# A six-sublayer decoder: transposed systems and decay tables in PSUM, and 30 context tiles beside each solve

**Trace summary.** The page is one execution under the profiler, slowest core; times in us unless marked ns, Lnnn a source line. Parts: engine busy times, 40 slices in busy tenths (PEclk is TensorE's granted clock), DMA queues, the critical chain, the costliest instruction groups (busy, mean ns, idle before and its releaser), DMA issues. The chain is left out here.

```text
span 3428.2 us, 45264 instructions
## 1 busy us (share of the span) xinstructions
PE 2972.7 (87%) x14908; PEld 2205.8 (64%) x14908; DVE 1995.2 (58%) x2952; ACT 1217.8 (36%) x2028; POOL 1229.3 (36%) x962
## 2 busy tenths in 40 slices
PE   6889889998998987865767768999999999999778
PEld 4439545863675475445733336888888888888665
DVE  6856776587557843231258445666767666676451
ACT  3233323233332321110112234555555555555330
POOL 2304330432143132003206246555655555564110
PEclk9999999989999998977978789999999999999979
DMA  1250034004301423747626221221212221221100
GB/s 40 60 164 19 20 96 145 8 13 139 102 15 34 142 71 158 313 158 259 236 76 185 84 105 63 70 74 63 80 60 75 69 75 60 79 66 55 38 38 11
DMA packets 268802, 309.92 MB, mean 90 GB/s; under 512 B 84544, under 2 KB 215568, under 8 KB 262816
## 3 DMA queue, kind: packets, MB, share of 16 engines
q1 hardware_dynamic: 210064, 194.52, 17.9%
q10 hardware_dynamic: 53760, 75.52, 6.7%
q0 software_dynamic: 4800, 37.63, 3.1%
HBM read 237.10 MB, written 73.29 MB: 91 GB/s over the span
## 5 line engine op out<-in xcount | busy, mean ns | idle before, releaser
L2223 POOL TENSOR_TENSOR gx_krms_sb<-gx_kmean_sb,minus_half_sb 125x4 f32<-125x4 f32 x192 | 193.9, 1010 | 422.2 <-DVE gx_kmean_sb L2270 422.1
L2091 PE MATMUL gx_ps_k<-ga_wk_sb,ga_piece_sb 128*125 128x512 f32 x1152 | 319.8, 416 | 7.6 <-PEq L1780 6.6
L2144 PE MATMUL gx_ps_o<-gx_pT_sb,gx_val_sb 125*128 125x224 f32 x1536 | 315.6, 355 | 0.0
L2114 PE MATMUL gx_ps_s<-gx_khalf_sb,gx_qhalf_sb 128*112 128x500 f32 x1152 | 293.6, 399 | 21.3 <-POOL gx_khalf_sb L2243 12.7
L2284 DVE TENSOR_REDUCE gx_negmax_sb<-gx_ps_s 112x1 f32<-112x1500 f32 x128 | 220.2, 1720 | 137.7 <-PE gx_ps_s L2114 137.5
L2144 PEld LDWEIGHTS gx_ps_o<-gx_pT_sb,gx_val_sb 125*128 125x128 f32 x1536 | 281.9, 191 | 0.3
L477 PE MATMUL gv_psv<-gv_wv_sb,gv_vraw_sb 128*128 128x512 f32 x576 | 263.3, 603 | 13.0 <-ACT gv_vstage_sb L485 12.8
L2243 POOL TENSOR_TENSOR gx_khalf_sb<-gx_kT_sb,gx_khalf_sb 128x1500 fp32r<-128x1500 f32 x64 | 217.0, 3391 | 75.1 <-ACT gx_khalf_sb L2210 75.1
L2114 PEld LDWEIGHTS gx_ps_s<-gx_khalf_sb,gx_qhalf_sb 128*112 128x112 f32 x1152 | 195.1, 176 | 74.0 <-ACT gx_prob_sb L2186 13.0
L2268 DVE TENSOR_REDUCE gx_kssq_sb<-gx_ksq_sb 125x4 f32<-125x512 f32 x192 | 131.6, 685 | 183.5 <-ACT gx_ksq_sb L2179 182.1
L2091 PEld LDWEIGHTS gx_ps_k<-ga_wk_sb,ga_piece_sb 128*125 128x125 f32 x1152 | 207.8, 190 | 47.1 <-issue 6.9
(11 more groups left out here) (322 smaller groups left out, 5940.8 us busy)
## 6 DMA issues: line engine op xcount, KB each, us to landing
gx_val_sb<-values_hbm SPq DMA_DIRECT2D x64, 768.0 KB, 5.0
values_hbm<-gv_vstage_sb ACTq DMA_DIRECT2D x144, 256.0 KB, 2.4
ca_kv_sb<-c_ctx SPq DMA_DIRECT2D x16, 1536.0 KB, 10.6
ca_kvT_sb<-c_ctxT SPq DMA_DIRECT2D x16, 1500.0 KB, 14.3
ga_raw_sb<-x_ctxT SPq DMA_DIRECT2D x48, 500.0 KB, 5.6
gv_vraw_sb<-c_ctxT ACTq DMA_DIRECT2D x72, 256.0 KB, 3.2
values_hbm<-fm_vstage_sb ACTq DMA_DIRECT2D x36, 256.0 KB, 2.5
scratch_q<-gq_qT_sb SPq DMA_DIRECT2D x8, 896.0 KB, 3.6
```

Of the source, the lines that this page charges most:

```text
L2091: last = nc.tensor.matmul(ps_k[0:KT, tile % 2, :], piece[:, slot, a, c, lo:lo + KT], wk[:, b, c, :], start=((c, a, b) == terms[0]), stop=( ...
L2114: last = nc.tensor.matmul(ps_s[0:PT, b, 0:KS], qhalf[:, j, of_q, 2 * h:2 * h + 2, :], khalf[:, h // 2 % 2, of_k, b * KS:(b + 1) * KS], sta ...
L2144: last = nc.tensor.matmul(ps_o[:, 0, 0:2 * PT], val[0:KT, h // 2 % 2, x, :], pT[:, x], start=(x == 0), stop=(x == NKT - 1))
L2223: nc.gpsimd.tensor_tensor(krms[:, tile % 2], kmean[:, tile % 2], k.minus_half[0:KT, 0:4], ALU.pow)\
```

**Old kernel.**

| What | us |
|---|---|
| median of three runs | 3434.71 |
| the profiled execution, its time and its span | 3430.02 and 3428.2 |
| PE busy, DVE busy, ACT busy over the span | 2972.7, 1995.2, 1217.8 |
| products of the solve (L643), x108, on DVE | 120.2 |
| reductions of the first group's solve (L647), x27, sum | 18.6 |
| building `apt` (L629), x256, on DVE | 125.3 |
| PE idle before the first decay product of the first group, until the DMA of `gv_wv_sb` (one wait) | 4.95 |
| the second round's decay products (L580) start on PE at 142.20, its tile (L477) at 143.71, so the pair takes | 1.5 |
| PE idle in `routed_experts` before L1339, until the DMA of `et_xr_sb` (one wait) | 39.0 |
| SyncE issues the store of the solved systems, group by group, at | 233.32, 554.32, 878.90, 1199.42 |
| SyncE issues the first load of `gdn_output`, group by group, at | 255.78, 575.90, 901.32, 1221.47 |
| SyncE issues the first load of the solving block (L460), group by group, at | 132.42, 453.49, 778.07, 1098.46 |

**Reference program.**

```python
def step(S, inp):
    q_t, k_t, v_t, b_t, d_t = inp
    Sk = jnp.einsum('bhi,bhipj->bhpj', k_t, S)
    dv = b_t[..., None] * (v_t - Sk)
    upd = jnp.einsum('bhi,bhpj->bhipj', k_t, dv)
    S = S * d_t[:, :, None, :, None] + upd
    o = jnp.einsum('bhi,bhipj->bhpj', q_t, S)
    return (S, o)
...
# layer 1, grouped attention: 4 key/value heads of 128 from ctx_2048, which nothing before it changes
inner = N_HEADS * HEAD_DIM
kv_dim = N_KV_HEADS * HEAD_DIM
'Wv': jax.random.normal(ks[4], (HIDDEN, kv_dim), jnp.float32) * s
```

**Change tried.** Three things are changed in the solving block. A copy on VectorE writes `asys` transposed into PSUM (`aturn`), and each product reads a row of it in place of a column of `asys`. The decay tables `dec` lie in two banks of PSUM instead of `prod`; for that the gate products have two banks instead of four. The return of the solved systems is split by halves over two queues, SyncE's and ScalarE's, ScalarE's behind its last tile; TensorE waits for the tiles' weights behind the first pair of decay products instead of ahead of it.

The tiles are dealt anew: 30 beside each solve, 16 in `routed_experts` (10 ahead of the experts and 6 behind them), 12 in `feature_products` and 44 in `feature_mix`. They are loaded from an input laid out by pairs of tiles (`c_pieces`), and `values_hbm` is laid out by tiles. Left out below are renamed arguments, the semaphores' lists and the lines that pass the new counts on.

```diff
@@ -65,7 +65,7 @@
 XG = XH // XKV
-GDN_BATCHES = 3
+SOLVE_TILES, ROUTED_TILES, PRODUCT_TILES = 30, (10, 6), 12
...
@@ -449,9 +449,9 @@
-    def __init__(self, nc, k, t, s, ctx, tag, ps, batch, tiles_before):
+    def __init__(self, nc, k, t, s, ctx, tag, ps, first, tiles_before):
         self.nc, self.k, self.t, self.s, self.ps = nc, k, t, s, ps
-        self.batch, self.before = batch, tiles_before
+        self.first, self.first_piece, self.before = *first, tiles_before
         self.w = sb(nc, ctx, f"{tag}_wv", [128, CC, XKV * XD])
...
@@ -462,9 +462,7 @@
             act.wait_ge(self.s.v_ps, self.before + 2 * (y - self.SLOTS + 1))
-        src = self.t["c_ctxT"][self.batch + y // (NKT // 2)]
-        lo = y % (NKT // 2) * 2 * KT
-        act.dma_start(self.raw[:, y % self.SLOTS], src[:, :, lo:lo + 256]).then_inc(self.s.v_raw[y % self.SLOTS], 16)
+        act.dma_start(self.raw[:, y % self.SLOTS], self.t["c_pieces"][self.first_piece + y]).then_inc(self.s.v_raw[y % self.SLOTS], 16)
...
@@ -484,7 +482,7 @@
         act.wait_ge(self.s.v_staged, self.before + x + 1)
-        act.dma_start(self.k.values_hbm[self.batch + x // NKT][:, x % NKT, :], self.stage[:, x % 2, :])\
+        act.dma_start(self.k.values_hbm[self.first + x], self.stage[:, x % 2, :])\
             .then_inc(self.s.v_out[x % 2], 16)
...
@@ -503,22 +501,30 @@
     prod = sb(nc, ctx, "gv_prod", [2 * SYS, 2, BLK, BLK])
-    ps_e = pb(nc, ctx, "gs_ps", 2)
-    ps = pb(nc, ctx, "gv_ps", 4)
+    ps_e = pb(nc, ctx, "gs_ps", 4)
+    aturn = ps_e[:].rearrange("q k n -> q (k n)")[:, 0:2 * BLK * BLK].rearrange("q (b c j) -> q b c j", b=2, c=BLK)
+    ps = pb(nc, ctx, "gv_ps", 2)
     ps_v = pb(nc, ctx, "gv_psv", 2)
-    made = ContextValues(nc, k, t, s, ctx, "gv", ps_v, grp * GDN_BATCHES, grp * (GDN_BATCHES * NKT))
+    made = ContextValues(nc, k, t, s, ctx, "gv", ps_v, (grp * SOLVE_TILES, grp * (SOLVE_TILES // 2)), grp * SOLVE_TILES)
     block = ctx.enter_context(nc.Block())
...
     urhs = asys[0:PT].rearrange("q b r c -> q (b r c)")[:, 0:8 * PT].rearrange("q (j v w) -> q j v w", j=2, v=4)
-    dec = [prod[0:PT].rearrange("q b r c -> q (b r c)")[:, j * 4 * (PT + 1):(j + 1) * 4 * (PT + 1)]
-           .rearrange("q (v w) -> q v w", v=4) for j in range(2)]
-    TILES = GDN_BATCHES * NKT
-    FILLS = range(PAIRS, 5 * PAIRS // 2), range(5 * PAIRS // 2, TILES)
+    dec = [ps_e[0:PT, 2 + j, 0:4 * (PT + 1)].rearrange("q (v w) -> q v w", v=4) for j in range(2)]
+    TILES = SOLVE_TILES
+    FILLS = range(PAIRS, 2 * PAIRS), range(2 * PAIRS, TILES)
...
         return grp * UNITS + u + 1
+
+    def return_systems(eng, half):
+        eng.wait_ge(s.t_out[half], 16 * (grp + 1))
+        eng.wait_ge(s.zeroed, grp + 1)
+        for b in range(2):
+            r0 = half * SEQ + b * BLK
+            eng.dma_start(k.tt[r0:r0 + BLK, :, r0:r0 + BLK],
+                          k.scratch_t[half, b].rearrange("m r c -> r m c")).then_inc(s.t_in, 16)
...
@@ -543,14 +549,8 @@
             sp.dma_start(k.scratch_t[half].rearrange("b m r c -> m b (r c)"),
-                         flat(tsys[half * SYS:(half + 1) * SYS])).then_inc(s.t_out, 16)
-        sp.wait_ge(s.t_out, 32 * (grp + 1))
-        sp.wait_ge(s.zeroed, grp + 1)
-        for half in range(2):
-            for b in range(2):
-                r0 = half * SEQ + b * BLK
-                sp.dma_start(k.tt[r0:r0 + BLK, :, r0:r0 + BLK],
-                             k.scratch_t[half, b].rearrange("m r c -> r m c")).then_inc(s.t_in, 16)
+                         flat(tsys[half * SYS:(half + 1) * SYS])).then_inc(s.t_out[half], 16)
+        return_systems(sp, 0)
...
@@ -572,22 +572,23 @@
     def _(pe):
-        pe.wait_ge(s.v_w, 16 * grp + 16)
         for p in range(PAIRS):
...
                     .then_inc(s.emm[j], 1)
+            if p == 0:
+                pe.wait_ge(s.v_w, 16 * grp + 16)
             made.product(pe, p, grp * (TILES // 2 // made.SLOTS))
...
                 u = q * PAIRS + p
-                if u >= 4:
-                    pe.wait_ge(s.silu, upto(u - 4))
+                if u >= 2:
+                    pe.wait_ge(s.silu, upto(u - 2))
                 for c in range(CC):
-                    last = nc.tensor.matmul(ps[0:PT, u % 4, :], k.xnT[:, c, p * PT:(p + 1) * PT], wz[:, c, :],
+                    last = nc.tensor.matmul(ps[0:PT, u % 2, :], k.xnT[:, c, p * PT:(p + 1) * PT], wz[:, c, :],
                                             start=(c == 0), stop=(c == CC - 1))
...
@@ -597,6 +598,7 @@
             made.load(act, y)
+        act.wait_ge(s.lead, 3 * grp + 2)
         for p in range(PAIRS):
...
@@ -608,9 +610,10 @@
                 act.wait_ge(s.z, upto(u))
-                nc.scalar.activation(k.gate[:, 2 * p + q, :], ps[0:PT, u % 4, :], ACT.Silu).then_inc(s.silu, 1)
+                nc.scalar.activation(k.gate[:, 2 * p + q, :], ps[0:PT, u % 2, :], ACT.Silu).then_inc(s.silu, 1)
             for x in FILLS[q]:
                 made.evict(act, x, TILES)
+        return_systems(act, 1)
...
@@ -632,16 +635,18 @@
                         op0=ALU.mult, op1=ALU.mult).then_inc(s.apt[j], 1)
-        dve.wait_ge(s.a_in, 32 * (grp + 1))
-        dve.wait_ge(s.t_zero, 2 * grp + 2)
         for j in range(2):
             dve.wait_ge(s.apt[j], 4 * PAIRS * (grp + 1))
+        dve.wait_ge(s.a_in, 32 * (grp + 1))
+        nc.vector.tensor_copy(aturn, asys[:].rearrange("m b j c -> m b c j")).then_inc(s.a_turned, 1)
+        dve.wait_ge(s.t_zero, 2 * grp + 2)
+        dve.wait_ge(s.a_turned, grp + 1)
         for c in range(1, BLK):
...
             nc.vector.tensor_tensor(prod[:, :, 0:c, 0:c], tsys[:, :, 0:c, 0:c],
-                                    asys[:, :, 0:c, c].unsqueeze(2).broadcast_to([2 * SYS, 2, c, c]),
+                                    aturn[:, :, c, 0:c].unsqueeze(2).broadcast_to([2 * SYS, 2, c, c]),
                                     ALU.mult).then_inc(s.prod, 1)
...
@@ -1294,6 +1299,8 @@
         res_out = (s.res_out0, s.res_out1, s.res_out2)
+        FIRST, EARLY, TILES = GROUPS * SOLVE_TILES, ROUTED_TILES[0], sum(ROUTED_TILES)
+        made = ContextValues(nc, k, t, s, ctx, "et", up[:, 0:2], (FIRST, FIRST // 2), 0)
         block = ctx.enter_context(nc.Block())
...
@@ -1328,6 +1336,10 @@
             last.then_inc(s.counted, 1)
+
+            pe.wait_ge(s.v_w, 16)
+            for x in range(EARLY):
+                made.product(pe, x, 0)
...
@@ -1343,6 +1355,8 @@
                     pe.wait_ge(w_in[i % WSLOTS], 16 * (i // WSLOTS) + 16)
+                    if i == 0:
+                        pe.wait_ge(s.v_staged, EARLY)
                     if i >= 2:
...
@@ -1361,9 +1375,15 @@
                     last.then_inc(s.downed, 1)
+            for x in range(EARLY, TILES):
+                made.product(pe, x, 0)
...
         def _(act):
+            for y in range(made.SLOTS):
+                made.load(act, y)
+            for x in range(EARLY):
+                made.evict(act, x, TILES)
             for n in range(ETILES + 1):
...
@@ -1377,6 +1397,9 @@
                     nc.scalar.copy(res[:, i % 3, :], down[:, i % 2, 0:HID]).then_inc(s.evicted, 1)
+            for x in range(EARLY, TILES):
+                made.evict(act, x, TILES)
+            made.finish(act, TILES)
...
@@ -1677,9 +1701,9 @@
         ps_v = pb(nc, ctx, "fm_psv", 2)
-        FIRST = GROUPS * GDN_BATCHES + 1
-        TILES = (BATCH - FIRST) * NKT
-        made = ContextValues(nc, k, t, k.fv, ctx, "fm", ps_v, FIRST, NKT)
+        FIRST = GROUPS * SOLVE_TILES + sum(ROUTED_TILES) + PRODUCT_TILES
+        TILES = BATCH * NKT - FIRST
+        made = ContextValues(nc, k, t, k.fv, ctx, "fm", ps_v, (FIRST, FIRST // 2), PRODUCT_TILES)
         s = sems(nc, ctx, "fm", "prod scored prod2 mixed out back turned copied")
...
@@ -2039,10 +2063,13 @@
+            by_batch = k.values_hbm.rearrange("(b x) k n -> b x k n", x=NKT)
+
             def load_values(batch, group, used):
                     sp.wait_ge(s.pv, used)
-                sp.dma_start(val[:, group % 2], k.values_hbm[batch][:, :, group * XD:(group + 1) * XD])\
+                sp.dma_start(val[:, group % 2], by_batch[batch][:, :, group * XD:(group + 1) * XD]
+                             .rearrange("x k n -> k x n"))\
                     .then_inc(s.val_in[group % 2], 16)
...
@@ -2620,6 +2647,8 @@
     o["c_ctxT"] = ctxT
+    o["c_pieces"] = f(np.stack([ctxT[:, :, :, y * 2 * KT:y * 2 * KT + 256] for y in range(NKT // 2)], axis=1)
+                      .reshape(BATCH * NKT // 2, 128, CC, 256))
     nat = np.zeros((BATCH, 128, NKT, HID), np.float32)
     o["c_ctx"] = nat
...
```

More of the change, by code:

```diff
@@ L855, in gated_delta_rule @@
         s = sems(nc, ctx, "gdn", "evac projected squared v_done ssq gm_done kq_done conv_done nsq_ready "
-                 "conv_step padded roots rnk2 lead a_out a_in solved t_out t_in t_zero zeroed prod "
+                 "conv_step padded roots rnk2 lead a_out a_in a_turned solved t_in t_zero zeroed prod "
```

(20 more changed lines are left out.)

**After the run.** New time over old: 0.992, so faster.

| What | before, us | after, us |
|---|---|---|
| median (four runs each) | 3434.9 | 3405.68 (3402.71 to 3412.35) |
| ratio, 95% interval | | 0.992 (0.9908 to 0.9932) |
| the profiled execution, its time and its span | 3430.02 and 3428.2 | 3408.52 and 3406.7 |
| the four solving blocks, mean | 123.0 | 109.2 |
| `routed_experts` and what lies around it (from 1509 and 1460) | 208.2 | 216.2 |

The change makes the kernel 0.8% faster, where 1.7% was forecast. The windows of the two profiled executions show where it went. First the kernel before, block by block: us from start to end, length, then the busy time of each engine with its instructions, the granted clock, DMA share and GB/s.

A forecast was written before the change was run, and what follows sets the result against it. Two chains, VectorE's and that of TensorE and ScalarE, were taken to end the solving block together. From 3434.7 us, 64 over four blocks came off and 9 were given back: about 3378 us, range 3350 to 3406.

The forecast's parts named there:

- two chains end the block together: Solving block: VectorE's chain and that of TensorE and ScalarE both end it; cutting one alone would give little.
- The solve: VectorE's products in the solving block fall from 30.0 us a group to 18.6, less 2 for the copy: 9.5 us.
- The tables: Solving block: with decay tables read from PSUM, VectorE's matrices fall below TensorE's pace, giving 5 us.
- the earlier start: Solving block: moving TensorE's late wait for the tiles' weights gives 3 us.
- The block's end: End of each solving block: with both chains cut, a block gains about 16 us, four blocks 64.
- The tiles' term: TensorE's tiles in the solving block: six fewer give 11 us, at 1.83 us each.
- ScalarE's half of the return: End of the solving block: ScalarE's part of the solved systems' return comes behind its last tile; no separate cost given.
- The store and return no longer meet the last tiles: End of the solving block: the solved systems' transfers avoid the last tiles, worth a few us more.
- What was given back: Later stretches: the moved tiles cost 7 us in the mix and 2 in the routed stage, 9 in the sum.
- So 7 us: Feature mix: eight more tiles cost 15 us, of which 8.51 us of idle time take up half.
- 2 us for contention: Routed stage: moved tiles fit 39.0 us of waiting ahead of the experts and 27.52 behind; 2 us lost.

**Why the prediction was wrong in size and right in direction.**

**The main cause of the outcome.** The kernel is faster because the change shortens both chains that end the solving block, VectorE's (by the copy and the tables in PSUM) and that of the tiles of `ctx @ Wv` (six fewer beside each solve): each of the four blocks falls from 123.0 to 109.2 us, 55.4 in all. With the tiles dealt as before, VectorE's part and the split return gave 120.4 us a block and 3420.97 us in all; the new deal alone gave 117.8 us a block and 3442.33 us, slower than the kernel before. The gain is roughly halved because the moved tiles and the moved code cost 29 us later: 8.0 around the routed experts, 13.5 in the feature mix, 7.4 from the grouped attention on. The forecast, 56 us less, was nearly twice what came, and 3405.68 us lies at the very edge of the stated range, 3350 to 3406. Its sum has a slip besides: 3434.7 - 64 + 9 is 3379.7, not 3378.

**That two chains end the block together was right.** The parts taken singly gave 2.7 + 5.2 = 7.9 us a block; both give 13.9. The 2.7 has the return's split in it, with ScalarE's half behind 36 tiles. Without the split it is an estimate that VectorE's part gives up to some 6 us a block, from 6.6 us between the last tile's store and the next block where 2.8 would do; with the 5.2 of the new deal that is still less than the 16.3 that both gave with both halves of the return on SyncE.

**The solve was right.** 9.5 us a group were forecast. The products fell to the reduction's time, 18.6 us a group from 30.0, as said; the copy took 3.08 us instead of 2, which leaves 8.4. The reason given for it, a contiguous operand in PSUM, was half wrong: read by column from PSUM the product takes the same 1673 ns, so in PSUM contiguity gained nothing. Nor are two operands in SBUF slow by themselves: an addition of two unit-step operands there took 1.09 ns an element, the old product with its stepped operand 1.99.

**The tables were right, the earlier start was not.** Forecast were 5 us for the tables and 3 for TensorE's late wait for the tiles' weights. SyncE issued the load of the stored matrices 38.4 us into the second block instead of 44.2, 5.8 of the 8. With the tables alone back in SBUF it came at 43.1 (mean), which puts some 4.5 us on the tables and little over 1 on the start. The first tile took back part of the start: in that block it ran 3.78 us at a granted clock of 0.50, the lower level, where it took 2.82 before.

**The block's end was priced too low.** 16 us a block were forecast, 13.9 came. The tiles' term was right: their last store is issued 102.8 us into the second block instead of 119.6. But ScalarE's half of the return, named in the prediction as standing behind its last tile, was priced at nothing: the next block starts 6.5 us behind that store instead of 2.8. With both halves on SyncE a block took 106.7 us, 16.3 less than before, and the kernel 3394.18 us. "The store and return no longer meet the last tiles" failed as well: six or seven tiles are still copied out behind the store of the solved systems, where it was eight, since both chains became shorter together.

**What was given back was the step that failed.** "So 7 us" for the mix and "2 us for contention" in the routed stage made 9; they were 13.5 and 8.0, and the 7.4 us of the grouped attention were in no term: 29 us in place of 9. (In the runs with the same 44 tiles the mix gave back 9.5 to 13.5.) The mix, after:

```profile
1850.70 8.45 PE L475 MATMUL fm_psv<-fm_wv_sb,fm_vraw_sb 128*128 128x512 f32 x12 [4.08 <-ACT fm_vstage_sb L483]
...
1858.98 1.70 PE L1754 MATMUL fm_ps<-ident_sb,fm_again_sb 112*128 112x112 f32 x16
```

TensorE waits 4.08 us in the midst of the last tiles, because a store does not leave its buffer (ScalarE waited 5.64 us for it) in the time in which the mixed rows are read back. In five other profiled executions with the same 44 tiles such a wait stands at the same place, 3.0 to 5.1 us long; that the reading back causes it is argued from the times, not shown. And behind that wait three tiles take 8.45 us, where three take 5.2 at full clock (1.72 a tile); the granted clock of those 20 us (1845 to 1865) is 0.80, so part of them ran at 1.2 GHz, the lower level. The transposes behind the tiles had waited 8.51 us for their rows before; now they start with no wait, 12.5 us later in the block (93.6 against 81.1). The idle time was taken for free room; but it lay behind the tiles, and the extra tiles fell into the time of the mix's own transfers.

In the routed stage the ten early tiles fitted the wait in length, as forecast:

```profile
1521.98 0.59 ACT L483 COPY et_vstage_sb<-et_up 128x512 f32<-128x512 f32 x1 [7.43 <-DMA values_hbm<-et_vstage_sb]
...
1534.21 1.12 PE L1351 MATMUL et_pt<-ident_sb,et_xr_sb 128*128 128x128 f32 x4 [17.21 <-DMA et_xr_sb<-slot_rows]
```

TensorE still waits 17.21 us there. But the first rows arrive 48.9 us after the block's first matmul instead of 43.0, and SyncE's load of the rows, which waits for the scattered ones, is issued 4.4 us later. The tiles' loads and stores are what was added beside the scattered rows and the experts' weights. Another 2.4 us are lost at the end, where six tiles' stores meet the results' return (20.1 us from its issue to the next block instead of 17.6). TensorE's idle time was free; the time of the transfers, by these figures, was not. With the tiles taken out of this stretch again it took 209.0 us, 0.8 more than before.

**The code's place** is an effect no row of the kernel before could show: the grouped attention's unchanged loop waits 2.1 us in each of five turns and the instruction queue moves 142 packets instead of 97, because code ahead of it was added. With TensorE's later code moved by another 116 instructions the waits and the 45 packets were gone, the stretch took 1523.5 us instead of 1528.7, and the kernel 3393.93 us; the rest of these 12 us lies in other blocks, and its cause stays open.

**What to carry to other kernels.**

When two chains end a block within a few microseconds of each other, price them together: shortening one gives little (here 2.7 or 5.2 us of 13.9), and the part that moves work out of the block must be charged with the transfers that it meets where it goes, not only with idle time of its engine. Put nothing that the block's end waits for behind the filler work of an engine whose order is fixed. After a change to the code in front of a long loop, look at the instruction queue's packets and at waits that nothing releases; if they have grown (here from 97 to 142 packets), the loop's unchanged code may be paying.

**What the runs showed of the hardware that was not expected.**

- VectorE's product of two fp32 operands: 2.90 us for 1458 elements with both in SBUF, one of them read with a step of 28 elements; 1.67 us with that one in PSUM, whether read with a step of 28 or of 1. Two operands in SBUF with a unit step are not slow: an addition of 3072 elements took 3.36 us. The Trainium skill, in "SBUF — State Buffer", section "Door 1: The DMA port swizzle", notes that SBUF has lines of 16 bytes and that each access that crosses to a new line pays, and that PSUM's lines have 8 bytes and any pattern there that isn't contiguous slows matmuls. The SBUF numbers agree in kind, 1.99 ns an element with the step and 1.09 without; for VectorE's reads of PSUM the two equal numbers show no such cost.
- The matrices' line gained from PSUM too: 224 elements take 563 ns with the tables in SBUF and 443 with them in PSUM. Its operands have a unit step, but the table is read as two overlapping rows that begin one element apart, and no run here tells what of the 120 ns is due to that.
- A copy of 1568 elements from SBUF to PSUM takes 1.80 us as it lies and 3.08 transposed.
- A long loop's own place in the program decides about its speed: 97 instruction packets against 142, and 2.1 us a turn, with the granted clock of a stretch around such a wait at 0.95 instead of 1.00 (the windows of one turn's part, 34.80 us against 31.84).
- A split of small transfers over a second engine's queue can lose: ScalarE's half was issued 12 us after SyncE's, and a block took 109.2 us instead of 106.7.
